# Attention over field pairs on eight cores: scores taken two steps at a time

### What is the reference?

```
linear_part = sum(lin_table[x], axis=1)
embd = V_table[x]                                    # batch x 40 fields x 64
pw = embd[:, :, None, :] * embd[:, None, :, :]       # all pairs of fields
h = relu(einsum('bijk,ka->bija', pw, W1) + b1)
scores = einsum('bija,ao->bijo', h, W2) + b2
probs = softmax(scores, axis=2)
weighted_embd = sum(sum(probs * pw, axis=2), axis=1)
return sigmoid(linear_part + weighted_embd @ Wf + bf)[:, 0]
```

### What was edited?

The scores of steps s-2 and s-1 are taken behind the hidden part of every odd step s, and none behind an even one. The ring `hid` holds six units in place of four. A block of scores is staged behind the ReLUs of step end+3 in place of end+1, and turned in step end+4 in place of end+2. The ring of products and the two pairs of PSUM banks stay as they are.

```diff
-HRING = 4
+HRING = 6
...
-        TURNS += [(g * NS + block_end(n) + 2, ("block", g, n)) for g in range(G) for n in range(NB)]
+        TURNS += [(g * NS + block_end(n) + 4, ("block", g, n)) for g in range(G) for n in range(NB)]
...
-                if s > 0:
-                    scores(*divmod(s - 1, NS))
+                if s % 2:
+                    for e in range(max(s - 2, 0), s):
+                        scores(*divmod(e, NS))
             scores(G - 1, NS - 1)
             for n in turns_after(G * NS, ("block",)):
                 turn_scores(n)
...
-                        if e * NS + block_end(n) + 1 == s:
+                        if e * NS + block_end(n) + 3 == s:
                             stage_block(e * NB + n)
```

### Where does the old version spend its time?

How to read it: one execution, slowest core, us unless ns; L and a number is a source line. 1 busy time by engine, 2 the same in 40 slices (tenths; PEclk the granted TensorE clock), 3 DMA queues, 4 the chain that set the end, 5 groups by cost and what they waited for, 6 DMA issues and landing times.

```text
span 456.8 us, 9886 instructions; the slowest of 8 cores (453.1 to 456.8 us)
## 1 busy us (share of the span) xinstructions
PE 369.2 (81%) x3721; PEld 125.4 (27%) x3721; DVE 320.9 (70%) x399; ACT 250.7 (55%) x257; POOL 211.1 (46%) x166
## 2 busy tenths in 40 slices
PE   0056498699999999999886798899997999999500
PEld 0011121123222322232221222224654544443100
DVE  0044258479986889848879775759888677884996
ACT  0133266376777677786754784576554355556502
POOL 5776578676767777767856765750000000000000
PEclk9998799799999999999998998899999799999955
DMA  1111001100000100010000000010000000000000
GB/s 21 26 22 29 20 18 20 20 18 16 16 19 16 20 17 18 16 22 16 18 19 16 18 19 20 18 20 3 3 3 4 3 2 1 1 1 0 1 1 0
DMA packets 6413, 6.15 MB, mean 13 GB/s; under 512 B 3676, under 2 KB 3808, under 8 KB 6368
## 3 DMA queue, kind: packets, MB, share of 16 engines
q0 software_dynamic: 5120, 5.34, 6.2%
q1 hardware_dynamic: 1248, 0.19, 0.3%
HBM read 5.51 MB, written 0.00 MB: 12 GB/s over the span
## 4 chain that ended last, share of the span: by engine, by line
PE 57%; DMA 14%; issue 12%; POOL 8%; DVE 7%; ACT 0%; POOLq 0%; DVEq 0%; ACTq 0%
PE ps L327 30%; PE ps L342 16%; POOL raw L260 8%; DMA raw<-lin_first,idx 7%; DMA raw<-lin_last,idx 7%; PE ps L313 5%; PE ps L299 2%; PE ps L279 2%; DVE dot L562 2%; PE ps L289 1%; DVE summed L564 1%; DVE mx L547 1%; DVE total L555 1%; DVE prod L452 1%; DVE table L521 1%
## 5 line engine op out<-in xcount | busy, mean ns | idle before, releaser
L411 ACT ACTIVATE hid<-ps,b_col 128x1024 f32<-128x1024 f32 x206 | 220.2, 1116 | 116.9 <-PE ps L327 114.8
L452 DVE TENSOR_TENSOR prod<-et 128x1024 f32<-128x1024 f32 x180 | 209.5, 1219 | 83.0 <-ACT et L376 70.9
L327 PE MATMUL ps<-prod,w 64*64 64x512 f32 x1648 | 209.4, 623 | 4.8 <-DVE prod L452 4.3
L260 POOL DMA_INDIRECT raw<-lin_first,idx x80 | 103.8, 1298 | 54.1 <-DMA raw<-lin_first,idx 24.3
L260 POOL DMA_INDIRECT raw<-lin_last,idx x80 | 106.5, 1331 | 39.6 <-issue 19.3
L342 PE MATMUL ps<-hid,w_slot 128*32 128x512 f32 x824 | 116.2, 632 | 0.4 <-ACT hid L411 0.4
L327 PEld LDWEIGHTS ps<-prod,w 64*64 64x64 f32 x1648 | 55.9, 136 | 157.9 <-issue 155.6
L279 PE MATMUL ps<-ident,raw 128*128 128x128 f32 x80 | 15.1, 319 | 52.2 <-DMA raw<-lin_last,idx 52.2
L342 PEld LDWEIGHTS ps<-hid,w_slot 128*32 128x32 f32 x824 | 16.5, 109 | 55.2 <-issue 52.9
L279 PEld LDWEIGHTS ps<-ident,raw 128*128 128x128 f32 x80 | 9.9, 159 | 67.6 <-issue 67.6
L313 PEld LDWEIGHTS ps<-scaled,et 64*40 64x40 f32 x1024 | 25.6, 192 | 8.2 <-issue 8.2
(11 more groups left out here) (36 smaller groups left out, 109.8 us busy)
## 6 DMA issues: line engine op xcount, KB each, us to landing
raw<-lin_first,idx POOLq DMA_INDIRECT x80, 2.8
raw<-lin_last,idx POOLq DMA_INDIRECT x80, 2.7
idx<-x_idx SPq DMA_DIRECT2D x2, 40.0 KB, 1.8
sorter<-sorting SPq DMA_DIRECT2D x1, 64.0 KB
w<-W SPq DMA_DIRECT2D x1, 32.0 KB
b_col<-b SPq DMA_DIRECT2D x2, 0.5 KB
w_col<-W SPq DMA_DIRECT2D x1, 0.5 KB
wf_col<-Wf SPq DMA_DIRECT2D x1, 0.5 KB
```

Source lines behind the costliest of these rows:

```text
L260: nc.gpsimd.indirect_dma_start(out=raw[:, g, r // HALVES, ROW * (r % HALVES):ROW * (r % HALVES + 1)], out_offset=None, in_=(lin_first, lin ...
L327: mm = nc.tensor.matmul(ps[K * xy:K * (xy + 1), 2 * (u % ZRING) + h, :], w1[half, :], prod[half, (g * NS + k) % RING, q, :], start=True, s ...
L411: nc.scalar.activation(hid[:, u % HRING, :], z, ACT.Relu, bias=b1_col[:, 0:1]).then_inc(hid_ready, 1)
L452: nc.vector.tensor_tensor(to[:, two].rearrange("p q (i x) -> p q i x", i=FPC), one.unsqueeze(1).to_broadcast([P, 2, FPC, P]), other[:, two ...
```

### What were the times without the change?

| | before |
|---|---|
| median time | 463.41 us |
| profiled execution: time, span | 458.39 us, 456.8 us |
| PE busy | 369.2 us (81%) |
| DVE busy | 320.9 us (70%) |
| ACT busy | 250.7 us (55%) |
| POOL busy | 211.1 us (46%) |
| ReLU, L411 | 206 of 1116 ns |
| product, L452 | 180 of 1219 ns |
| hidden, L327 | 1648 matmuls, 209.4 us |
| scores, L342 | 824 matmuls, 116.2 us |

### What was predicted before the run?

Gathers bound the kernel to about 307 us, then TensorE, then VectorE from 419 us. +5.6 for the moved turn, -1 for pairing, +0.5 unhidden: about +5, 468.5 us, 8 times in 10 between 464 and 474.

### Faster or slower?

New time over old: 1.0081, so slower.

The changed kernel takes 466.86 us (median of 20 runs) beside 462.51 us for the kernel before on the same chip (20 runs). The ratio of the two is 1.0081, 95% interval 1.0055 to 1.0108: 0.81% slower, 3.7 us, with 2.5 to 5.0 us as the interval. (The ratio leaves disturbed runs out, the medians do not.)

What follows compares the result with a forecast made beforehand.

Steps and rivals of the forecast that it cites:

- The moved turn: Behind hidden part 100, block 2's turn comes after 10.4 us against 4.75, so VectorE's tail starts 5.6 us later.
- Nothing in the tail shrinks: VectorE's tail, which bounds the kernel from 419 us on, starts 5.6 us later and gets no shorter.
- A change of kind on TensorE costs 0.13 us: Each switch between hidden part and scores on TensorE costs 0.13 us; a pair of steps drops two, saving 0.26 us.
- A pair of steps takes 6.1 us: With two hidden parts in a row, units wait for PSUM banks, so a pair takes 6.1 us against 5.74.
- the 8 us forecast: Stalls of pairing over the 23 pairs of steps from 84 to 229 us cost TensorE 8 us.
- The gathers hide it: Waits for gathers behind the 23 pairs take up the 8 us of stalls; 0.5 us is not hidden.
- Pairing gains about 1 us behind step 77: Where products of scaled fields or dots stand between hidden parts, the stall is filled and about 1 us is saved.

### Why was the prediction right?

The cause of the loss is the turn of one block of scores, block 2 of group 1, which stands two steps later and starts VectorE's tail, the last 34 us of the kernel. With this turn alone moved in the kernel before, it took 467.89 us beside 463.81 (ratio 1.0116, 1.0084 to 1.0149). With scores in pairs, but this turn and the scores of the last eight steps put back, it took 464.22 us beside the same 463.81 (ratio 1.0019, 0.9986 to 1.0052). Forecast were 468.5 us, 5 us more than before; measured were 466.86 us, 0.81% or 3.7 us more. The direction and the mechanism held. Several terms were off, and the largest came near its size partly by luck. In what follows a hidden part is the work of TensorE with W1 in one step, in units that each fill a pair of PSUM banks, which ScalarE's ReLU empties. A turn of fields is TensorE's transpose of gathered rows, the last of them in step 76.

- **The moved turn: +5.6 us forecast, +5.8 us in the trace, partly by luck.** The forecast was 10.4 us from the start of hidden part 100 to the turn, in place of 4.75, as four whole hidden parts, one pair of scores and two stalls of 0.5 us. Measured were 10.52 us on every core. But the last of the 104 steps has one unit only, so its hidden part takes 1.09 us in place of 1.87. What made up for it was not in the sum, or was too small there: the two stalls are 0.64 us each, the whole hidden part behind a stall takes 2.1 us, as its second unit waits for the ReLU too, and the turn waits 0.39 us for ScalarE to stage the block. The rows are below. Without the stalls, with the turn alone moved in the kernel before, the stretch is 9.81 us, 5.06 more than before.
- **Nothing in the tail shrinks: held.** From the first row maximum of group 1 to the end it is 34.1 us in both. VectorE works this part off in a fixed order that begins with this block, so all of it moves.
- **A change of kind on TensorE costs 0.13 us: held.** Two sets of scores in a row take 1.85 us in the chain of waits after, against 2 x 1.00, and a hidden part that follows products of scaled fields takes 1.72 to 1.74 us against 1.88 behind scores. Each is 0.14 to 0.15 us a change. The Trainium skill, "TensorEngine Tiling (Array Packing)", section "Key Properties", says that changing the tiling mode drains TensorE; hidden (64x64 tiles) and scores (128x32) are two such modes. The trace agrees in that a change between them costs time, and does not show what the time goes into.
- **A pair of steps takes 6.1 us: too little, 6.46 us measured.** The step that failed let the third and fourth unit start at the instant at which the ReLU ahead of them ends. The trace after has 0.31 us between the end of the first ReLU and the third unit, and the second hidden part ends at 4.60 us where 4.2 was forecast. So TensorE lost more from step 10 to step 56 than the 8 us forecast: that stretch took 156.2 us (84.50 to 240.68) after, and 143.7 us before without the wait at its end, 12.5 us more.
- **The gathers hide it: held, with more room than was counted.** With the gathers of group 1 left out of both kernels the change costs 21.7 us (463.55 against 441.82), 18.4 of them ahead of step 76. With them, on the same chip, the turn of fields of step 76 came 1.0 us later with scores in pairs (311.0 against 310.0 us), and it came 1.4 us later in the profiled executions of before and after (307.9 against 306.5). Forecast were 0.5 us. Executions of one kernel differ by as much: the mean span of the eight cores of the kernel before lies between 457.3 and 460.3 us over 18 runs on one chip. So this term is not known to better than a microsecond. The room is nearly used up: waits for gathers between 60 and 300 us fell from 17.7 to 2.9 us.
- **Pairing gains about 1 us behind step 77: held, 1.3 us.** From the last turn of fields to hidden part 100 it is 105.2 us in place of 106.4. Six pairs of steps gain 0.28 us each, as the two fences of chains below show for one of them, and five gain 0.14. That would be 2.4 us, an estimate from these rows. About 1 us of it goes into waits for VectorE which the forecast did not have: it copies block 1 of group 1 out of its bank, now two steps later, and the wait for that before the next products of scaled fields is 3.6 us on all eight cores where it was 2.84; another wait of 0.25 us is new on seven cores. Why the first became longer stays open.

The last steps ahead of the turn in the timeline after, on the slowest core:

```profile
417.46 2.09 PE L327 MATMUL ps<-prod,w 64*64 64x512 f32 x16 [0.64 <-ACT hid L412]
...
423.92 1.09 PE L327 MATMUL ps<-prod,w 64*64 64x512 f32 x8 [0.64 <-ACT hid L412]
425.40 1.13 PE L289 MATMUL ps<-sorter,stage 128*128 128x128 f32 x8 [0.39 <-ACT stage L392]
```

The wait for VectorE, in the timeline before and in the timeline after:

```profile
352.91 2.46 PE L313 MATMUL ps<-scaled,et 64*40 64x40 f32 x96 [2.84 <-DVE table L529]
...
363.33 2.45 PE L313 MATMUL ps<-scaled,et 64*40 64x40 f32 x96 [3.61 <-DVE table L530]
```

Two steps with products of scaled fields in the chain of waits before (start, length, link), 326.96 to 337.03, 10.07 us:

```profile
326.96 1.88 PE ps L327 x16
328.83 2.16 PE ps L313 x91
331.00 0.99 PE ps L342 x8
...
337.03 1.88 PE ps L327 x16
```

Two steps of the same kind in the chain after, 343.05 to 352.84, 9.79 us:

```profile
343.05 1.88 PE ps L327 x16
344.93 2.17 PE ps L313 x90
347.10 1.72 PE ps L327 x15
...
350.99 1.85 PE ps L342 x16
352.84 1.43 PE ps L327 x9
```

By means of the cores the sum is 5.8 us for the turn, less 1.3 for pairing behind step 76, and 1.4 ahead of it: 5.9 us, which is what the two profiled executions differ by (464.35 - 458.39 = 5.96). Over 20 runs of each the difference is 3.7 us (2.5 to 5.0). The two executions overstate it: that of the kernel before, 458.39 us, is faster than each of its 20 runs, the fastest of which took 459.21. The 5.8 us is the same on all cores and the stretch ahead of step 76 depends on when gathers land, so that stretch is the one most likely to differ; its length was not measured over many runs.

### What carries over to other kernels?

A change in the order of work has to be priced at the last place where the order is felt: here the last few of 104 steps decide, because an engine's tail starts with one block's turn, and everything ahead of it stands behind gathers. Putting two steps of the same kind together saves the changes of kind, but it also asks the buffers between them for twice the depth. By the trace, deepening the ring behind the ReLU does nothing for the PSUM banks ahead of it. The last steps have to be counted as the program has them: here the last one is half as long as the others. And a change that reads as nearly neutral may have eaten a reserve: these stalls put off step 76 by about 1 us with the gathers and by 18 us without.

### What was not expected of the hardware?

A wait of TensorE cost more than its own length. In the kernel before it stood idle from 241.9 to 245.4 us, waiting for gathers, and the work behind that ran at a lower clock. Windows of the trace before (window, length, busy us and instructions of PE, PEld, DVE, ACT and POOL, granted clock, DMA share, GB/s):

```profile
236.00:241.90 5.90, 5.90 (x52) 1.39 (x48) 5.90 (x6) 4.39 (x5) 4.57 (x3) 1.00 0.10 17
241.90:245.40 3.50, 0.01 (x2) 0.01 (x1) 3.40 (x2) 1.40 (x2) 2.03 (x3) 1.00 0.11 19
245.40:250.40 5.00, 4.98 (x28) 1.36 (x28) 4.63 (x5) 1.31 (x2) 3.15 (x3) 0.66 0.08 17
250.40:255.00 4.60, 4.60 (x44) 1.06 (x40) 3.79 (x4) 3.53 (x4) 3.01 (x4) 1.00 0.08 14
```

The granted clock of 0.66 in the third window is a mix of the two levels, 1.2 and 2.4 GHz. The chain of waits before prices it:

```profile
246.05 1.59 PE ps L342 x8
247.63 2.92 PE ps L327 x16
250.56 0.99 PE ps L342 x8
```

Scores took 1.59 us in place of 0.99 and the hidden part 2.92 in place of 1.88: 1.6 us lost behind a wait of 3.5 us. The waits that end at 276 us (2.73 us long) and at 293 us (1.98 us) are followed by slow work of the same size, those of 2.3 and 2.6 us at 261 and 229 us are not. Nor does the length of a wait alone decide it: the wait for VectorE in step 85 is 2.84 us on all eight cores, and behind it core 1 lost nothing (granted clock 1.00 from 350.9 to 355.9 us), while core 4 worked at a granted clock of 0.50 from 352.9 to 357.9 us and lost 1.7 us. The Trainium skill, "TensorE: Matmul & The Clock Gate", section "Part 1: The HAM clock gate", says that the array's default is the throttled state and activity releases it. The trace agrees as far as it goes: the low clock follows a wait, and in the window from 250.4 us, behind work of TensorE, it is 1.00 again.

Three times 1.6 us is about 5 us. With the 13.5 us of waits it gives 18.4 us for what the gathers of group 1 cost the kernel before. With these gathers left out, the last turn of fields starts 19.9 us earlier (290.1 against 310.0 us on the same chip), and from 230 to 292 us TensorE is busy 62.00 us of 62.00 at a granted clock of 1.00. So the slow work is the greater part of the 7 us that the waits alone leave unexplained: by them that kernel would have taken 449 us, and it took 441.82. It also fits that 18.4 us of stalls could be hidden nearly whole behind 13.5 us of waits: in the kernel after, stalls of 0.6 us left the granted clock at 1.00 (window 150.98 to 157.44), and with the long waits of group 1 their slow work went away. That is a sum from rows, and no run takes the slow work away alone.
